# Four PSUM banks for the second convolution, normalisation in halves, mask products ahead of a delayed row copy, and the output stored in three pieces

**Trace summary.** One profiled execution on the slowest core, in us unless ns is written; L12 is line 12 of the kernel. 1 busy time (PEld: TensorE's weight loads), 2 busy tenths in 40 slices (PEclk: granted clock), 3 DMA queues, 4 the chain that ended last, 5 costly groups with the idle time before them and its releaser, 6 DMA issues.

```text
span 694.3 us, 7044 instructions
## 1 busy us (share of the span) xinstructions
PE 592.9 (85%) x2500; PEld 376.0 (54%) x2500; DVE 387.1 (56%) x711; ACT 217.6 (31%) x375; POOL 176.4 (25%) x169
## 2 busy tenths in 40 slices
PE   1968989898889869999999998987648797999996
PEld 1423366453345545777778756643214554668775
DVE  6899964986493442344531673366467556753220
ACT  0411102726456556203450455102213611111110
POOL 0000003403152303318240082553210545311000
PEclk9989979959879978999999998999768998999999
DMA  8401000000000000001100000000000000000001
GB/s 331 158 0 69 1 0 1 16 1 16 1 17 15 2 0 1 1 0 30 50 1 1 0 1 0 0 1 0 0 1 0 0 2 0 0 1 1 1 0 60
DMA packets 7074, 13.57 MB, mean 20 GB/s; under 512 B 2000, under 2 KB 5120, under 8 KB 6400
## 3 DMA queue, kind: packets, MB, share of 16 engines
q1 hardware_dynamic: 4448, 7.83, 3.4%
q10 hardware_dynamic: 2592, 5.30, 2.1%
HBM read 11.03 MB, written 1.05 MB: 17 GB/s over the span
## 4 chain that ended last, share of the span: by engine, by line
PE 58%; DVE 21%; issue 8%; ACT 6%; POOL 4%; DMA 1%; SPq 0%; DVEq 0%; POOLq 0%; ACTq 0%
PE bank L1610 16%; PE bank L1521 16%; PE bank L1727 5%; PE bank L1477 3%; PE bank L1535 3%; DVE U L1087 3%; PE bank L1668 3%; DVE U L1412 2%; DVE U L1094 2%; PE bank L1466 2%; DVE U L1082 2%; DVE XH L1127 1%; PE bank L1686 1%; PE bank L1568 1%; DVE HT L1273 1%
## 5 line engine op out<-in xcount | busy, mean ns | idle before, releaser
L755 POOL TENSOR_TENSOR U<-HT,U 128x512 f32<-128x512 f32 x54 | 58.4, 1103 | 111.4 <-PE bank L1727 62.1
L1345 DVE TENSOR_TENSOR bank<-bank,U 128x512 f32<-128x512 f32 x54 | 37.5, 698 | 49.9 <-PE bank L1727 42.1
L768 POOL TENSOR_TENSOR RSTD<-VEPS,NHALF 128x4 f32<-128x4 f32 x12 | 12.2, 1016 | 192.0 <-DVE VEPS L1116 192.0
L1521 PE MATMUL bank<-XTH,WUGH 128*128 128x512 f32 x128 | 57.7, 451 | 1.5 <-DVE X L1170 1.5
L1610 PE MATMUL bank<-WDN,HT 128*128 128x256 f32 x256 | 57.1, 379 | 1.1 <-DVE HT L1277 1.1
L1727 PE MATMUL bank<-U 128*128 128x512 f32 x96 | 50.8, 639 | 5.7 <-POOL U L755 3.0
L1610 PEld LDWEIGHTS bank<-WDN,HT 128*128 128x128 f32 x256 | 48.5, 190 | 11.1 <-issue 4.9
L1277 DVE SCALAR_TENSOR_TENSOR HT<-bank,WSUG,SG 128x512 f32<-128x512 f32 x32 | 23.9, 750 | 53.5 <-PE bank L1521 37.8
L1521 PE MATMUL bank<-XT,WGHOST 128*128 128x512 f32 (+1 forms) x96 | 44.4, 613 | 10.8 <-DVE WGHOST L1099 9.3
L1610 PE MATMUL bank<-WGHOST,HT 128*128 128x256 f32 (+1 forms) x192 | 50.0, 417 | 4.1 <-DVE HT L1273 2.1
L1521 PE MATMUL bank<-XTL,WUGH 128*128 128x512 f32 x128 | 50.7, 396 | 0.0
(11 more groups left out here) (205 smaller groups left out, 1100.8 us busy)
## 6 DMA issues: line engine op xcount, KB each, us to landing
U<-in_w_ug ACTq DMA_DIRECT2D x2, 1024.0 KB, 11.3
U<-in_w_in SPq DMA_DIRECT2D x1, 1344.0 KB, 5.6
U<-in_gu_idx SPq DMA_DIRECT2D x1, 1120.0 KB, 7.5
X<-in_x SPq DMA_DIRECT2D x2, 512.0 KB, 10.3
WDN<-in_w_dn ACTq DMA_DIRECT2D x2, 512.0 KB, 13.4
U<-in_w_qkv SPq DMA_DIRECT2D x1, 1024.0 KB, 4.7
U<-HT SPq DMA_DIRECT2D x16, 64.0 KB, 2.0
out_dram<-X SPq DMA_DIRECT2D x1, 1024.0 KB, 4.5
```

The lines of the kernel that those rows point to most:

```text
L755: nc.gpsimd.tensor_tensor(W[n % WBUFS].rearrange("p (h c) -> p h c", c=HP), xd, ft.unsqueeze(2).to_broadcast([P, NH, HP]), ALU.mult).then_ ...
L1345: nc.vector.tensor_tensor(heads(src[:, :]), heads(src[:, :]), spread(FQ, lv - 1, t), ALU.mult).then_inc(freed, 1)
L1521: ins = nc.tensor.matmul(dst[0:rows, :], w, xt, start=(t == 0), stop=(t == len(terms) - 1))
```

**Old kernel.**

| | before |
|---|---|
| time, median of 3 runs | 692.47 us (690.76 to 699.13) |
| profiled execution: its time, its span | 696.07 us, 694.3 us |
| TensorE matmul busy | 592.9 us (85%) |
| TensorE weight load busy | 376.0 us (54%) |
| VectorE busy | 387.1 us (56%) |
| ScalarE busy | 217.6 us (31%) |
| GpSimd busy | 176.4 us (25%) |
| chain that ended last | TensorE 58%, VectorE 21%, issue 8%, ScalarE 6%, GpSimd 4% |

**Task.**

```python
x = x + 0.5 * L0_ffn(norm(x))     # table-looked-up weights, 688 wide, silu(gate) * up
x = x + L0_attn(norm(x))          # 128 heads, 32 largest and 32 smallest keys
x = x + 0.5 * L0_ffn(norm(x))
x = x + 0.5 * L1_ffn(norm(x))     # Hadamard transforms, 1024 wide
x = x + L1_attn(norm(x))          # Mamba-like scan, below
x = x + 0.5 * L1_ffn(norm(x))

def L1_attn(u):
    z, xBC, dt = split(u @ in_proj_w.T)              # 512, 768, 64 columns
    x, B, C = split(silu(causal_conv4(xBC) + conv_b))
    dt = softplus(dt + dt_bias); A = -exp(A_log)
    y = scan(x * dt, dt * A, B, C) + x * D           # 64 heads of 8, state 128
    yg = y * silu(z)
    return rmsnorm(yg) * norm_weight @ out_proj_w.T
```

**Modification.** The schedule is rearranged, and no arithmetic is added. The convolution of sequence 1 gets banks 0 to 3 in place of 2 and 3, its time-step product bank 7, and the tables, transposes and mask product of sequence 1 banks of their own. Phase 9 and 10 normalise two token tiles at a time, with other steps between. The logarithm steps come earlier. The copy of the transposed rows (`rows`) and the coefficients (`coef`) become steps of their own behind the mask products, with a semaphore to GpSimd. The down-projection at the end of three feed-forward phases runs all tiles but the last before the last one. The output goes out in three DMAs (halves of 4, 2 and 2 token tiles) in place of one, and the residual of phase 10 moves ahead of the units of phase 11. In the scan, the end of chunks 0 and 1 (`yg`) comes one round later, on VectorE as before.

```diff
--- before.py
+++ after.py
@@ -90,7 +90,8 @@
         return [("tail", p, i, m0, n if m1 is None else m1) for i in ((0, 1) if j is None else (j,))]
 
     def end(p):
-        return tail(p) + [("resid", p)]
+        n = TILES_OF.get(PHASES[p][0])
+        return (tail(p, 0, 0, n - 1) + tail(p, 0, n - 1, n) + tail(p, 1) if n else tail(p)) + [("resid", p)]
 
     out = look(0, [], norm(0) + folds(0, 1)) + [("stats", 1), ("xhat", 1)] + units(0, 0, 1) + [("front", 1)]
     out += look(1, units(1, 0, 1) + folds(2), folds(3), folds(4), folds(5))
@@ -153,7 +154,7 @@
         steps += [("off", b, 2)] + at(7, 3) + [("off", b, 3)] + at(7, 2) + lev(2, 6) + at(7, 0) + lev(3, 6) + at(7, 1)
         for r in range(8, 14):
             steps += lev(2, 13 - r) + at(r, 0)
-            steps += {8: [("yg", b, 0), ("own", b, 2), ("own", b, 3)], 9: [("yg", b, 1)]}.get(r, [])
+            steps += {8: [("own", b, 2), ("own", b, 3)], 9: [("yg", b, 0)], 10: [("yg", b, 1)]}.get(r, [])
             steps += lev(3, 13 - r) + at(r, 1)
         return steps
 
@@ -172,30 +173,32 @@
     def each(kind, b, n):
         return [(kind, b, i) for i in range(n)]
 
-    out += [("dt", 0)] + conv(0, 0) + conv(0, 1) + taps(0, 0) + log(0, 0) + conv(0, 2) + taps(0, 1) + log(0, 1) + units(7, 4, 5)
+    out += [("dt", 0)] + conv(0, 0) + conv(0, 1) + log(0, 0) + taps(0, 0) + log(0, 1) + conv(0, 2) + taps(0, 1) + units(7, 4, 5)
     out += conv(0, 3) + silu(0, 0) + taps(0, 2) + conv(0, 4) + silu(0, 1) + taps(0, 3) + units(7, 5, 6)
     out += conv(0, 5) + silu(0, 2) + taps(0, 4) + [("z", 0, 0)] + silu(0, 3) + taps(0, 5) + units(7, 6, 7) + [("z", 0, 1)] + silu(0, 4, 5)
-    out += each("cum", 0, CUMS) + [("G", 0), ("xt", 0, 0), ("xt", 0, 1)] + units(7, 7) + [("xt", 0, 2), ("xt", 0, 3), ("z", 0, 2), ("z", 0, 3)]
-    out += tail(7, 0, 0, 4)
+    out += [("z", 0, 2), ("z", 0, 3), ("G", 0)] + units(7, 7) + each("cum", 0, CUMS)
+    for t in range(T):
+        out += [("xt", 0, t), ("rows", 0, t)]
+    out += [("coef", 0)] + tail(7, 0) + tail(7, 1, 0, 2)
     out += rounds(0, {
-        (0, 0): tail(7, 0, 4, 6), (0, 2): tail(7, 0, 6, 8), (1, 0): tail(7, 1, 0, 2), (1, 1): tail(7, 1, 2, 4),
-        (2, 0): tail(7, 1, 4, 6), (2, 1): tail(7, 1, 6, 8), (3, 0): [("resid", 7)], (3, 1): [("stats", 9)],
-        (4, 1): [("rstd", 9)], (5, 0): [("xhat", 9)], (6, 0): [("front", 9)], (6, 1): [("dt", 1)],
-        (7, 3): conv(1, 0), (7, 2): conv(1, 1), (7, 0): taps(1, 0, 1, 2), (7, 1): taps(1, 0, 3) + conv(1, 2),
-        (8, 0): taps(1, 1, 1, 2), (8, 1): taps(1, 1, 3) + silu(1, 0) + conv(1, 3), (9, 0): taps(1, 2, 1, 2), (9, 1): taps(1, 2, 3) + silu(1, 1) + conv(1, 4),
-        (10, 0): log(1, 0), (10, 1): taps(1, 3, 1, 2), (11, 0): log(1, 1) + taps(1, 3, 3) + silu(1, 2) + conv(1, 5), (11, 1): taps(1, 4, 1, 2),
-        (12, 0): log(1, 2) + taps(1, 4, 3) + silu(1, 3), (12, 1): log(1, 3) + taps(1, 5, 1), (13, 0): taps(1, 5, 2, 3), (13, 1): silu(1, 4, 5),
+        (0, 0): tail(7, 1, 2, 4), (0, 2): tail(7, 1, 4, 6), (1, 0): tail(7, 1, 6, 8), (1, 1): [("resid", 7)], (2, 0): [("stats", 9)],
+        (4, 0): [("xhat", 9, 0)], (4, 1): [("rstd", 9), ("xhat", 9, 1)], (5, 0): [("front", 9)], (5, 1): [("dt", 1)],
+        (6, 0): conv(1, 0), (6, 1): conv(1, 1) + log(1, 0), (7, 3): conv(1, 2), (7, 2): conv(1, 3), (7, 1): taps(1, 0, 1, 2),
+        (8, 0): taps(1, 0, 3) + log(1, 1), (8, 1): taps(1, 1, 1) + silu(1, 0), (9, 0): taps(1, 1, 2, 3) + conv(1, 4), (9, 1): log(1, 2) + silu(1, 1),
+        (10, 0): taps(1, 2, 1, 2) + conv(1, 5), (10, 1): taps(1, 2, 3) + log(1, 3), (11, 0): taps(1, 3, 1, 2) + silu(1, 2), (11, 1): taps(1, 3, 3) + taps(1, 4, 1),
+        (12, 0): taps(1, 4, 2, 3) + silu(1, 3), (12, 1): taps(1, 5, 1), (13, 0): taps(1, 5, 2, 3), (13, 1): silu(1, 4, 5),
     })
-    out += each("cum", 1, CUMS) + [("yg", 0, 2), ("yg", 0, 3), ("G", 1), ("xt", 1, 0), ("xt", 1, 1)] + each("yT", 0, T) + [("xt", 1, 2), ("xt", 1, 3)]
+    out += each("cum", 1, CUMS) + [("xt", 1, 0), ("xt", 1, 1), ("G", 1), ("yg", 0, 2), ("yg", 0, 3), ("xt", 1, 2), ("xt", 1, 3)]
+    out += each("yT", 0, T) + each("rows", 1, T) + [("coef", 1)]
     out += rounds(1, {
-        (0, 0): tail(8, 0, 0, 2), (0, 2): tail(8, 0, 2, 4), (0, 1): [("rr", 0)], (1, 0): tail(8, 1, 0, 2), (1, 1): tail(8, 1, 2, 4),
-        (2, 0): [("z", 1, 0), ("resid", 8)], (2, 1): [("z", 1, 1), ("stats", 10)], (3, 0): [("z", 1, 2)], (3, 1): [("rstd", 10), ("z", 1, 3)],
-        (4, 1): [("xhat", 10)], (5, 1): [("front", 10)], (6, 1): units(10, 0, 1), (7, 2): units(10, 1, 2),
+        (0, 0): tail(8, 0, 0, 2), (0, 2): tail(8, 0, 2, 4), (0, 1): [("rr", 0)], (1, 0): tail(8, 1, 0, 2), (1, 1): tail(8, 1, 2, 4) + [("resid", 8)],
+        (2, 0): [("z", 1, 0)], (2, 1): [("z", 1, 1), ("stats", 10)], (3, 0): [("z", 1, 2)], (3, 1): [("z", 1, 3)],
+        (4, 0): [("xhat", 10, 0)], (4, 1): [("rstd", 10), ("xhat", 10, 1)], (5, 1): [("front", 10)], (6, 1): units(10, 0, 1), (7, 2): units(10, 1, 2),
         (8, 1): units(10, 2, 3), (9, 1): units(10, 3, 4), (11, 0): units(10, 4, 5), (12, 1): units(10, 5, 6),
     })
     out += [("yg", 1, 2), ("yg", 1, 3), ("rr", 1)] + units(10, 6, 7) + each("yT", 1, T) + units(10, 7) + tail(9)
     out += [("resid", 9), ("stats", 11)] + tail(10, 0) + [("xhat", 11)] + tail(10, 1, 0, 4) + [("front", 11)] + tail(10, 1, 4, 8)
-    out += units(11, 0, 1) + [("resid", 10)] + units(11, 1) + end(11)
+    out += [("resid", 10)] + units(11) + end(11)
     own_place = [step[1] for step in out if step[0] == "rstd"]
     return sum([[step, ("rstd", step[1])] if step[0] == "stats" and step[1] not in own_place else [step] for step in out], [])
 
@@ -315,6 +318,9 @@
         elif kind == "oT":
             for k in range(2):
                 use(6 + k, "oT", at[0], k)
+        elif kind == "G" and at[0]:
+            use(5, "G", 1)
+            use(6, "BT", 1)
         elif kind == "G":
             scan("G", at[0])
             scan("BT", at[0])
@@ -323,7 +329,13 @@
         elif kind == "st":
             use(6 + at[1] % 2, kind, *at)
         elif kind in ("conv", "dt") and at[0]:
-            use(2 + (at[1] % 2 if kind == "conv" else 1), kind, *at)
+            use(at[1] % 4 if kind == "conv" else 7, kind, *at)
+        elif kind == "cum" and at[0]:
+            use(4 + at[1] % 4, kind, *at)
+        elif kind == "xt" and at[0]:
+            use(at[1], kind, *at)
+        elif kind == "yT" and not at[0]:
+            use((7, 4, 5, 6)[at[1]], kind, *at)
         elif kind == "z" and at[0]:
             use(6 + at[1] % 2, kind, *at)
         elif kind in ("conv", "dt", "z", "xt", "cum", "yT"):
@@ -560,6 +572,7 @@
         xdt_ready = sem("xdt_ready")
         masks_blank = sem("masks_blank")
         own_ready = sem("own_ready")
+        coef_ready = sem("coef_ready")
         w_ready = sem("w_ready")
         yg_ready = sem("yg_ready")
         ss_ready = sem("ss_ready")
@@ -627,11 +640,14 @@
                 copied(sp, "up", 5, M0 - 1)
                 sp.dma_start(WIN, w_in).then_inc(win_in, 16)
             last = max(name[1] for name in USES if name[0] == "tail")
-            for p in (last - 1, last):
-                for j in range(2):
+            outs = out.rearrange("(t p) d -> p t d", p=P)
+            for p, tiles in ((last - 1, ((1, 0, 4),)), (last, ((0, 4, 6), (1, 6, 8)))):
+                for j, lo, hi in tiles:
+                    if p < last:
+                        copied(sp, "tail", p, 0)
                     copied(sp, "tail", p, j)
-            sp.dma_start(out.rearrange("(t p) d -> p t d", p=P), X[:, :, :]).then_inc(out_done, 16)
-            sp.wait_ge(out_done, 16)
+                    sp.dma_start(outs[:, lo:hi, :], X[:, lo:hi, :]).then_inc(out_done, 16)
+            sp.wait_ge(out_done, 48)
 
 
         WLIST = [step for step in SCHEDULE if step[0] == "st" or (step[0] == "lev" and step[3])]
@@ -758,6 +774,7 @@
             def own_term(b, t):
 
                 copied(pool, "xt", b, t)
+                pool.wait_ge(coef_ready, b + 1)
                 xt = XTOK[:, t, :].rearrange("p (h c) -> p h c", c=HP)
                 coef = COEF.rearrange("p (t h) -> p t h", t=T)[:, t, :]
                 nc.gpsimd.tensor_tensor(xt, xt, coef.unsqueeze(2).to_broadcast([P, NH, HP]), ALU.mult).then_inc(own_ready, 1)
@@ -1012,7 +1029,7 @@
                 elif kind == "G":
                     src = full(act, "BT", *at)
                     nc.scalar.activation(BT[at[0]], src[:, :], ACT.Copy).then_inc(emptied("BT", *at), 1)
-                elif kind == "xt":
+                elif kind == "rows":
                     b, t = at
                     if b:
                         act.wait_ge(ss_ready, T)
@@ -1115,7 +1132,7 @@
                 link(ins)
                 nc.vector.tensor_scalar(VEPS[:, :], MV[:, :, 1], EPS, None, ALU.add).then_inc(var_ready, 1)
 
-            def xhat(p):
+            def xhat(p, half=None):
 
                 b = PHASES[p][1]
                 i = NORMS.index(p)
@@ -1123,7 +1140,7 @@
```

(15 more changed lines are left out.)

**Outcome.** The kernel now needs 3.6% less time.

The changed kernel took 669.18 us (median of 4 runs, 668.79 to 670.3), the kernel before 693.82 us in the runs beside it (690.76 to 699.13, 4 runs): a ratio of 0.964 with a 95% interval of 0.9576 to 0.9703, 24.6 us less. Some executions of these kernels run in a slower state, and the ratios in this document leave those out. The profiled execution of the changed kernel took 668.83 us, with a span of 667.0 us where that of before had 694.3 us.

What follows compares the result with a forecast made beforehand. Where the change acts most, no engine was taken as full: TensorE and VectorE wait on each other in fixed order. Terms summed to 28 us, 692.5 - 28 = 664.5 us; predicted 664 us, range 653 to 678 us.

Steps and rivals of the forecast that it cites:

- The step on the banks: Second pair of chunks of sequence 0: four banks open the circle of waits; about 14 of 19.3 us go.
- Its list of VectorE's work: Same stretch: 13.4 us of additions, 9.1 us of multiplications, some 8 us of logarithm and chunk ends remain.
- the term of the opening: Start of sequence 0's scan: earlier logarithm steps and z products bring its tables some 2 us forward.
- The 2 us for the first halved norm: First halved norm, with its earlier statistics: about 2 us gained.
- The halved norm in the scan of sequence 1: Second halved norm lets the scan go on during part of TensorE's 4.00 us wait: 2 us.
- The hand-over between the sequences: Mask products no longer wait behind tables; 3.71 us of transposes begin while VectorE still works: 3 us.
- The end: Closing down-projections 2 us together over three phases, earlier residual 1 us, smaller last store 2 us.
- The way to the other side: VectorE's fixed order delays the in-place multiplications, keeping the stretch's length; new waits add some 5 us: about 697 us.

Runs made afterwards that it cites:

- another kernel with the same list up to there: The changed kernel with two banks, convolution tiles 2 to 5 asked for later, the new places of additions and logarithm steps kept: 666.74 us, ratio 0.9594.
- a kernel with the old list there: The kernel before with only the end of the change: 686.1 us, ratio 0.9875.
- the faster kernel: The changed kernel, 669.18 us, compared there with the changed kernel whose opening was put back in the order of before, 674.5 us.

**Why the prediction was right.**

The prediction was 664 us, with a range of 653 to 678 us; 669.18 us was measured. The forecast gain was 28 us; the traces differ by 27.3 us and the medians by 24.6 us.

**The main cause.** Of the 27.3 us, 16.8 us come from the second pair of chunks of sequence 0, during which the convolution of sequence 1 is computed. In the kernel before, each convolution product from the third on was asked for right behind the addition that emptied its bank, and the scan's next product stood behind it in TensorE's fixed order. TensorE waited 19.3 us for VectorE there, and VectorE waited 23.6 us for the scan products held up behind. With that part alone (two banks and the old order) put back into the changed kernel, the stage took 70.3 us against 51.0 us, and the kernel 686.8 us. With the old order but four banks the wait was 0.0 us, the stage 50.5 us and the kernel 666.7 us. With two banks, but each product asked for one half-round (one level of one chunk) behind the addition that frees its bank, the stage was 50.7 us and the kernel 666.7 us. So the cause is the distance in the list between the addition that empties a bank and the product that asks for it again; four banks make that distance, and so does the order.

**The step on the banks was right, and a little too small.** It said that with four banks a tile is asked for only long after its bank was emptied, that this opens the circle between the two engines, and that VectorE's own work remains; 14 us were estimated of the 19.3 us, and 16.8 us came. TensorE's idle time in the stage fell from 23.3 to 10.0 us, and its matmul time from 44.5 to 41.0 us at a mean granted clock of 0.93 in place of 0.80; the forecast counted nothing for the second. Its list of VectorE's work was short: it came to some 30 us, with 8 us for logarithm and chunk ends, where the logarithm alone takes 8.1 us in the kernel before and VectorE is busy for 39.2 us of the stage. Nor is VectorE's work what remains: followed back through the stage, the chain of waits of the changed kernel lies about 29 us on TensorE and 14 us on VectorE. What the forecast did not say is that the order would have done the same without the banks.

Perfetto Trace Analysis, a page of the Trainium skill, says in its section on optimization strategy that consistent bubbles can mean that there isn't enough SBUF or PSUM for the next tile. The runs agree in that two more banks took the wait from 19.3 to 0.0 us; they add that two banks were enough once the requests were moved.

**Opening and first norm: the sum was short, and put down to the wrong part.** The prediction had 2 us for the earlier logarithm and z products and 2 us for the halved first norm with its earlier statistics. The stage, from the step product of sequence 0 to the transposes of the next norm, gained 6.9 us. With only the opening put back (the start of the scan block, up to its first state product), and the halved norm left in, the stage was 80.8 us again, as in the kernel before, and the opening 52.2 us against 46.8 us. So the term of the opening was mis-sized: 5.4 us for 2 us. TensorE stood 3.9 us before the tables of sequence 0 until GpSimd had finished the logarithm, and the 18 table products behind that wait took 5.8 us against 4.0 us, at a granted clock of 0.97 against 1.00 in the mean over the opening. The 2 us for the first halved norm are not shown: the piece behind the opening took 28.9 us with whole norms, 27.3 us in the changed kernel and 28.7 us in another kernel with the same list up to there.

**The halved norm in the scan of sequence 1: 2 us forecast, none seen.** The scan took 79.0 us before and 77.7 us after, but 77.5 us in a kernel with the old list there. The step that failed is that the halves let the scan go on during the wait: a half of the norm stands in VectorE's order ahead of the scan's own multiplication, so the wait changed its place. With whole norms put back TensorE waited 2.8 us before the transposes of the norm and 1.5 us before the scan's products; with halves it waited 0.6 and 3.7 us. Both sums are 4.3 us. Around the norm TensorE was idle for 3.5 us in the kernel before too. The forecast took the 4.00 us of normalisation on the chain for TensorE's wait; TensorE did scan products during part of it and waited 2.8 us.

**The hand-over between the sequences: 3 us forecast, 0.8 us lost.** From the last mask product to the first state product of sequence 1 the kernel before and the one with the end alone changed took 9.0 and 8.9 us, the changed kernel 9.8 us. The transposes of the finished chunks were expected to run while VectorE still works, and the mask products no longer to wait behind the tables. What the changed kernel does there is shown by its chain of waits (start, us, what):

```profile
518.76 0.67 DVE HT L1341
...
520.52 2.07 DVE U L1351 x6
522.59 0.61 DVE HT L1371
...
524.67 0.70 DVE U L1373
...
525.40 0.72 ACT U L1064 x2
526.12 0.47 ACT HT L1068
...
527.45 0.62 ACT HT L1068
...
528.16 2.05 PE bank L1762 x2
```

VectorE does the mask products (L1341 to L1351) and then, in series, the ends of the last two chunks (L1371, L1373). Only then can the last chunk be squared, transposed and copied on ScalarE (L1064, L1068). The first state product of sequence 1 (L1762) waits for that copy: the change gave the fourth transposed tile bank 6, and the state product writes bank 6. Before, the chunk ends ran while ScalarE made the tables. The mechanism that was forecast is there in part: the mask products lost their wait of 0.6 us for the tables, and eight of the 16 transposes ran while VectorE did the mask products. But the other eight waited 3.9 us for the ends of the last two chunks, and the gain went into this new series. That moving the bank or the chunk ends would bring the 3 us was not tried.

**The end: 4 us forecast, 5.5 us seen.** The closing down-projection, the residual and the store were put at some 1, 1 and 2 us. Another 1 us was forecast for the two earlier closing down-projections; they lie in the first stage, whose length went from 386.9 to 395.3 us between kernels with the same steps there, so it can't be told whether it came. With the end alone put on the kernel before, its stage fell from 66.6 to 61.0 us, and the kernel took 686.1 us, a ratio of 0.9875 (0.9821 to 0.9929). In the kernel before TensorE waited 1.1 us for the last multiplication and 1.5 us for the residual in this stage, and no wait is left there; the last store, 256 KB in place of 1024 KB, landed in 2.1 us in place of 4.5 us. These add up to 5.0 us of the 5.5 us; the matmul time of the stage fell by 0.5 us as well (58.2 to 57.7 us), at a granted clock of 1.00 in place of 0.97.

```profile
out_dram<-X SPq DMA_DIRECT2D x1, 512.0 KB, 3.0
out_dram<-X SPq DMA_DIRECT2D x2, 256.0 KB, 2.1
```

These are the store rows of the changed kernel's DMA issues, with size and us to landing.

So the sum was near in part by luck. By the stages of the two traces, banks, opening with first norm, and end were too small by 2.8, 2.9 and 1.5 us, hand-over and second norm too large by 3.8 and 0.7 us, and the first stage, in which kernels with the same list differ by up to 8.4 us, was 2.4 us longer. The way to the other side, that additions and chunk ends would delay the multiplications until nothing was gained, did not come about: VectorE still had 12 us free in the stage.

**What to carry to other kernels.**

When an engine's idle time before one group of instructions is released by another engine that empties its buffer, look at where the request stands in the fixed order, not only at how many buffers there are: a request moved a step or two away from the release is worth as much as more buffers (50.7 against 50.5 us here). Splitting an instruction in an engine's order moves a wait rather than removing it, if the half stands ahead of other work on the critical chain. A wait that an engine keeps need not cost time: with 6.8 us of TensorE's waits for the additions left, the stage was as short as with none.

**What the runs showed of the hardware.**

The granted clock cost time where TensorE was busy without a break. The same 55 matmuls at the start of the stage with the second convolution took 16.0 us at a granted clock of 1.00 (the level of 2.4 GHz) and 20.3 us at a mean of 0.77, with 0.50 (the level of 1.2 GHz) in the first 7.9 us; in the 6.1 us ahead of that, at 0.93, TensorE had been busy for 1.5 us. In the faster kernel a stretch at the low level lay ahead of the stage (0.54 from 456.0 to 461.3 us). The 35.0 us behind had the same clock, 0.90, and the same length in both. That two kernels with different orders and numbers of banks took 50.5 us at a mean of 0.83 and 50.7 us at 0.93 therefore does not show that the clock is without effect. Stores of 256, 512 and 1024 KB landed 2.1, 3.0 and 4.5 us after their issue, so a quarter of the bytes still took nearly half of the time.
